# Attention without bias products; gate of the second feed-forward from x itself; third norm in groups of four tiles, its rows stored 8 tiles later

### What does this kernel compute?

```python
x = x + 0.5 * ffn(layernorm(x), Wg, W1, b1, W2, b2)
x = x + attn(layernorm(x), Wq, bq, Wk, bk, Wv, bv, Wo, bo)
x = x + 0.5 * ffn(layernorm(x), Wg, W1, b1, W2, b2)

def attn(x):                      # phi(z) = elu(z) + 1
    q, k, v = phi(x @ Wq.T + bq), phi(x @ Wk.T + bk), x @ Wv.T + bv
    numer = einsum(q, cumsum(k outer v)); denom = einsum(q, cumsum(k))
    return (numer / (denom + 1e-6)) @ Wo.T + bo

def ffn(x):
    logits = x @ Wg; top_w, top_i = top_k(logits, 2); w = softmax(top_w)
    return sum(w[e] * (gelu(x @ W1[e] + b1[e]) @ W2[e] + b2[e]) for e in the two chosen)
```

### Which lines change?

The host hands over the four attention matrices transposed and side by side, and the four biases in one row. TensorE folds them once, with a centring matrix (identity less 1/128): the projection uses centred weights, each with bias/128 added to every row, and 1.0 is added to the shift of the attention's norm, so that the product brings the bias along. The two-row bias products of each tile go, and so does VectorE's split of the biases. GpSimd adds `bo` to x, two tiles at a time. The gate of the second feed-forward takes the transpose of x itself and a centred Wg; the gap of the two logits is scaled by the norm's root later. The root and shift of the third norm are made for four tiles at a time; ScalarE writes tile i - 8 in step i, and the last eight tiles after the attention. The first part of the second ranking has 14 tiles in place of 12. The attention's loops are written out.

```diff
-            for k, w in enumerate((Wq, Wk, Wv, Wo)):
-                sp.dma_start(w_raw[:, k, :], w).then_inc(attn_in, 16)
...
+            sp.dma_start(w_attn[:, :], Wa).then_inc(attn_in, 16)
+            sp.dma_start(bias[:, :], ba).then_inc(attn_in, 16)
             for t in range(NT):
                 sp.dma_start(b2_rep[t * E:(t + 1) * E, :], b2).then_inc(b2_in, 16)
...
-        PARTS = (((0, NT // 2), (NT // 2, NT)), ((0, NT - CH), (NT - CH, NT)))
+        PARTS = (((0, NT // 2), (NT // 2, NT)), ((0, NT - 2), (NT - 2, NT)))
...
+                    for t in range(NT):
+                        sp.wait_ge(xn_ready, NT + t + 1)
+                        sp.wait_ge(xn_stored, 16 * (NC + t))
+                        sp.dma_start(rows[t], xn_ring[:, t % 2, :]).then_inc(xn_stored, 16)
...
+            def add_bo(j):
+                pool.wait_ge(xa_sb, 2 * j + 2)
+                x2 = x[:, 2 * j:2 * j + 2, :]
+                g.tensor_tensor(x2, x2, w_fold[:, QD:].unsqueeze(1).to_broadcast([P, 2, P]), ALU.add).then_inc(bo_added, 1)
+            for i in range(NT):
+                outer(i)
+                if i == 0:
+                    reciprocal_root(1, CH, NT)
+                    pool.wait_ge(fold_sb, 2)
+                if i % 2 == 0:
+                    add_bo(i // 2)
+                if i >= CH + 2 and i % CH == 2:
+                    ln3_moments(i // CH - 1)
+            ln3_moments(NC - 1)
...
+            def norm_3(t):
+                act.wait_ge(ln3_ready, t // CH + 1)
+                if t >= 2:
+                    act.wait_ge(xn_stored, 16 * (NC + t - 1))
+                s.activation(xn_ring[:, t % 2, :], x[:, t, :], ACT.Identity,
+                             bias=shift_3[:, t:t + 1], scale=rstd_3[:, t:t + 1]).then_inc(xn_ready, 1)
...
+            NORM_LAG = 2 * CH
+            for i in range(NT):
...
+                if i >= NORM_LAG:
+                    norm_3(i - NORM_LAG)
+            post(NT - 1)
+            for t in range(NT - 2, NT):
+                turned_3(t, xn_tail_bank(t))
+            for t in range(NT - NORM_LAG, NT):
+                norm_3(t)
             ffn(1)
...
+                v.tensor_scalar(shift[:, a:b], shift[:, a:b], 1.0, None, ALU.add).then_inc(shift_ready, 1)
...
+                    if f == 1 and k == 0:
+                        residual(NT - 1)
+                        moments(NT - 1)
                     dve.wait_ge(dve_step, steps[0])
                     link(v.tensor_reduce(rank[:, a:b, :], beats[:, a:b, :, :], AX.X, ALU.add))
...
+                mm(banks[:, 1, 0:E], center[:, :], wg[:, :], start=True, stop=True)
+                mm(banks[:, 7, 0:QD], per_feature[:, :], bias[:, 0:QD], start=True, stop=False)
+                mm(banks[:, 7, 0:QD], center[:, :], w_attn[:, 0:QD], start=False, stop=True)
+                mm(banks[:, 7, QD:], tri[0:1, :], bias[:, QD:], start=True, stop=True).then_inc(fold_ps, 1)
...
+            def turn_3(t, bank):
+                pe.wait_ge(x_attn, t + 1)
+                at_least(pe, xnT_sb, NC + t)
+                pe.transpose(bank, x[:, t, :], ident[:, :]).then_inc(xnT_ps, 1)
...
-                mm(qkv_bank, ones2[:, :], bias_2[:, 0:QD], start=True, stop=False)
                 pe.wait_ge(xaT_sb, i + 1)
-                mm(qkv_bank, xaT[:, r, :], wqkv, start=False, stop=True).then_inc(qkv_ps, 1)
+                mm(qkv_bank, xaT[:, i % 2, :], wqkv, start=True, stop=True).then_inc(qkv_ps, 1)
...
-                mm(proj_bank, ones2[:, :], bias_2[:, QD:], start=True, stop=False)
-                mm(proj_bank, mT[:, r, :], w_attn[:, 3, :], start=False, stop=True).then_inc(proj_ps, 1)
+                mm(proj_bank, mT[:, i % 2, :], w_attn[:, QD:], start=True, stop=True).then_inc(proj_ps, 1)
```

More of the change, by code:

```diff
@@ L92, in macaron_kernel @@
         wg = sb("wg", [P, E])
[L93 to L99, removed]
+        wg_mid = sb("wg_mid", [P, E])
+        w_attn = sb("w_attn", [P, QD + P])
+        bias = sb("bias", [1, QD + P])
+        w_fold = sb("w_fold", [P, QD + P])
         x = sb("x", [P, NT, P])
@@ L115, in macaron_kernel @@
         shift = sb("shift", [P, NT])
[L117 to L123, removed]
+        halves_3 = sb("halves_3", [P, CH, 2])
+        apart_3 = sb("apart_3", [P, CH])
+        apart_quarter_3 = sb("apart_quarter_3", [P, CH])
+        var_3 = sb("var_3", [P, CH])
+        halves_scale = sb("halves_scale", [P, CH, 2])
+        quarter = sb("quarter", [P, CH])
+        eps = sb("eps", [P, CH])
         rstd_3 = sb("rstd_3", [P, NT])
@@ L378, in _ @@
             g.memset(eps[:, :], LN_EPS).then_inc(const_step, 1)
-            pool.wait_ge(const_step, 14)
+            g.memset(center[:, :], -1.0 / D).then_inc(const_step, 1)
+            pool.wait_ge(const_step, 15)
+            g.affine_select(out=center[:, :], in_=center[:, :], compare_op=ALU.not_equal, fill=1.0 - 1.0 / D, base=0,
+                            pattern=[[-1, P]], channel_multiplier=1).then_inc(center_ready, 1)
             g.memset(vx[:, :, :, :], 1.0).then_inc(consts, 1)
@@ L421, in _, with outer @@
             reciprocal_root(0, 0, CH)
-            def outer(i, r):
+            def outer(i):
+                r = i % 2
                 pool.wait_ge(phi_sb, i + 1)
@@ L430, in outer @@
                 g.tensor_tensor(o4, k4, v4, ALU.mult).then_inc(kv_sb, 1)
[L432 to L465, removed]
+            def ln3_moments(b):
+                t = b * CH
+                pool.wait_ge(stats_ready, NT + t + CH)
+                at_least(pool, ln3_ready, b)
+                st = stats[:, t:t + CH, :]
+                g.tensor_tensor(halves_3[:, :, :], st[:, :, 1:3], st[:, :, 4:6], ALU.add).then_inc(ln3_step, 1)
+                g.tensor_tensor(apart_3[:, :], st[:, :, 1], st[:, :, 4], ALU.subtract).then_inc(ln3_step, 1)
+                pool.wait_ge(ln3_step, b * 7 + 2)
+                g.tensor_tensor(halves_3[:, :, :], halves_3[:, :, :], halves_scale[:, :, :], ALU.mult).then_inc(ln3_step, 1)
+                g.tensor_tensor(apart_quarter_3[:, :], apart_3[:, :], quarter[:, :], ALU.mult).then_inc(ln3_step, 1)
+                pool.wait_ge(ln3_step, b * 7 + 4)
+                g.tensor_tensor(apart_3[:, :], apart_3[:, :], apart_quarter_3[:, :], ALU.mult).then_inc(ln3_step, 1)
+                g.tensor_tensor(var_3[:, :], halves_3[:, :, 1], eps[:, :], ALU.add).then_inc(ln3_step, 1)
+                pool.wait_ge(ln3_step, b * 7 + 6)
+                g.tensor_tensor(var_3[:, :], var_3[:, :], apart_3[:, :], ALU.add).then_inc(ln3_step, 1)
+                pool.wait_ge(ln3_step, b * 7 + 7)
+                g.tensor_tensor(rstd_3[:, t:t + CH], var_3[:, :], minus_half[:, 0:CH], ALU.pow).then_inc(ln3_root, 1)
+                pool.wait_ge(ln3_root, b + 1)
+                g.tensor_tensor(shift_3[:, t:t + CH], halves_3[:, :, 0], rstd_3[:, t:t + CH], ALU.mult).then_inc(ln3_ready, 1)
@@ L530, in _, with turned_3, norm, pre @@
             ffn(0)
[L532 to L548, removed]
+            def norm_3(t):
[4 more added lines that the diff above has]
+                             bias=shift_3[:, t:t + 1], scale=rstd_3[:, t:t + 1]).then_inc(xn_ready, 1)
+            def turned_3(t, bank):
+                act.wait_ge(xnT_ps, NC + t + 1)
+                s.copy(xnT[:, (t % 2) * P:(t % 2 + 1) * P], bank).then_inc(xnT_sb, 1)
+            def norm(i):
+                if i == CH:
                     act.wait_ge(shift_ready, 2)
                 at_least(act, xa_ps, i - 1)
-                s.activation(xa[:, r, :], x[:, bass.ds(i, 1), :].rearrange("p a d -> p (a d)"), ACT.Identity,
-                             bias=shift[:, bass.ds(i, 1)], scale=rstd[:, bass.ds(i, 1)]).then_inc(xa_sb, 1)
-            def pre(i, r, gate=None):
+                s.activation(xa[:, i % 2, :], x[:, i, :], ACT.Identity,
+                             bias=shift[:, i:i + 1], scale=rstd[:, i:i + 1]).then_inc(xa_sb, 1)
+            def pre(i):
+                r = i % 2
                 act.wait_ge(xa_ps, i + 1)
@@ L569, in pre, with post @@
                 s.activation(expo[:, r, :], neg[:, r, :], ACT.Exp, scale=-1.0).then_inc(exp_sb, 1)
-            def post(i, r):
+            def post(i):
                 act.wait_ge(m_ps, i + 1)
                 at_least(act, proj_ps, i - 1)
-                s.copy(mT[:, r, :], m_bank).then_inc(mT_sb, 1)
+                s.copy(mT[:, i % 2, :], m_bank).then_inc(mT_sb, 1)
             act.wait_ge(consts, 14)
             act.wait_ge(shift_ready, 1)
-            norm(0, 0)
-            norm(1, 1)
@@ L580, in _ @@
[L580 to L586, removed]
+            norm(0)
+            norm(1)
+            pre(0)
+            pre(1)
+            norm(2)
+            NORM_LAG = 2 * CH
+            for i in range(NT):
                 act.wait_ge(qT_ps, i + 1)
                 at_least(act, inter_ps, i - 1)
[L589 to L596, removed]
-                else:
-                    turned_3(gate, r, xn_bank)
-                if not (known and i + 3 >= NT):
```

(164 more changed lines are left out.)

64 lines of the change are left out of this document (28 added, 36 removed).

### Where does the old version spend its time?

The page is one execution under the profiler, slowest core; times in us unless marked ns, Lnnn a source line. Parts: engine busy times, 40 slices in busy tenths (PEclk is TensorE's granted clock), DMA queues, the critical chain, the costliest instruction groups (busy, mean ns, idle before and its releaser), DMA issues. The chain is left out here.

```text
span 383.5 us, 8324 instructions
## 1 busy us (share of the span) xinstructions
PE 311.3 (81%) x1964; PEld 246.4 (64%) x1970; DVE 231.8 (60%) x622; ACT 123.1 (32%) x343; POOL 229.5 (60%) x301
## 2 busy tenths in 40 slices
PE   2865699888988894799999999567799999989940
PEld 1833489787877771366677776323688787878820
DVE  5899264334433447979888889698344343433456
ACT  2215343332332230324455553332343332332300
POOL 5127567777777760264655556527677777777720
PEclk9996699999999998789999999755999999999995
DMA  7530457655555517000000000002565555555347
GB/s 216 147 112 4 114 153 191 163 164 157 153 144 160 162 50 220 0 0 0 15 14 14 14 9 22 28 0 70 144 191 156 145 158 164 157 149 149 111 132 217
DMA packets 35361, 41.87 MB, mean 109 GB/s; under 512 B 4808, under 2 KB 21840, under 8 KB 35344
## 3 DMA queue, kind: packets, MB, share of 16 engines
q1 hardware_dynamic: 30352, 31.44, 29.2%
q0 software_dynamic: 4992, 10.23, 9.7%
HBM read 33.39 MB, written 8.26 MB: 109 GB/s over the span
## 5 line engine op out<-in xcount | busy, mean ns | idle before, releaser
L402 POOL DMA_INDIRECT xg<-xn_rows,src_row x78 | 75.9, 972 | 32.8 <-issue 22.3
L409 POOL DMA_INDIRECT y_rows<-y_tile,dst_row x78 | 76.8, 985 | 24.5 <-issue 21.4
L1014 PE MATMUL banks<-xgT,w1b 128*128 128x128 f32 x624 | 88.0, 285 | 1.8 <-DMA w1b<-in_W1b 0.9
L1023 PE MATMUL banks<-w,h_act 128*128 x624 | 87.5, 284 | 0.2
L753 DVE TENSOR_TENSOR h_pre<-banks,w1b 128x512 f32<-128x512 f32 x78 | 53.9, 691 | 55.8 <-PE banks L1014 52.4
L1014 PEld LDWEIGHTS banks<-xgT,w1b 128*128 128x128 f32 x624 | 77.8, 196 | 4.0 <-issue 1.3
L1023 PEld LDWEIGHTS banks<-w,h_act 128*128 128x128 f32 x624 | 75.5, 191 | 4.6 <-issue 1.1
L763 DVE COPY y_tile<-banks 128x128 f32<-128x128 f32 x78 | 22.7, 291 | 63.9 <-DMA y_rows<-y_tile,dst_row 57.3
L506 ACT COPY xgT<-banks 128x128 f32<-128x128 f32 x78 | 20.7, 265 | 126.1 <-PE banks L1033 124.8
L513 ACT ACTIVATE h_act<-h_pre 128x512 f32<-128x512 f32 x78 | 49.3, 632 | 5.4 <-DVE h_pre L753 5.4
L430 POOL TENSOR_TENSOR kv<-qk,vx 128x1024 f32<-128x1024 f32 x16 | 31.5, 1968 | 30.6 <-DVE qk L793 30.6
(11 more groups left out here) (181 smaller groups left out, 413.7 us busy)
## 6 DMA issues: line engine op xcount, KB each, us to landing
w1b<-in_W1b SPq DMA_DIRECT2D x78, 258.0 KB
y_back<-y_rows SPq DMA_DIRECT2D x16, 256.0 KB, 5.1
xg<-xn_rows,src_row POOLq DMA_INDIRECT x78
y_rows<-y_tile,dst_row POOLq DMA_INDIRECT x78
x<-in_L_attn_x SPq DMA_DIRECT2D x4, 256.0 KB, 3.9
xn_rows<-xn SPq DMA_DIRECT2D x4, 256.0 KB, 3.0
xn_rows<-xn_ring SPq DMA_DIRECT2D x16, 64.0 KB, 1.5
out<-x SPq DMA_DIRECT2D x4, 256.0 KB, 3.0
```

The lines of the kernel that those rows point to most:

```text
L402: g.indirect_dma_start(out=xg[:, n % RING, :], out_offset=None, in_=xn_rows[f][:, :], in_offset=bass.IndirectOffsetOnAxis(ap=src_row[:, n: ...
L409: g.indirect_dma_start(out=y_rows[f][:, :], out_offset=bass.IndirectOffsetOnAxis(ap=dst_row[:, i:i + 1], axis=0), in_=y_tile[:, i % RING, ...
L1014: last = mm(h_bank(q)[:, c * P:(c + 1) * P], w1b[:, q, c * P:(c + 1) * P], xgT[:, q, :], start=True, stop=True)
L1023: last = mm(y_bank(r), h_act[:, r, c * P:(c + 1) * P], w2[:, bass.ds(col + c * P, P)], start=(c == 0), stop=(c == FC - 1))
```

### How long did it take before?

| what | value |
|---|---|
| time, median of 3 runs (lowest to highest) | 384.39 us (383.88 to 384.56) |
| the profiled execution, its own time | 385.23 us |
| its span | 383.5 us |
| granted TensorE clock, mean | 0.925 |
| busy share: PE, DVE, ACT, POOL | 81%, 60%, 32%, 60% |
| attention, by the timeline | about 160 to 242.4 us |
| routing of the second layer | 242.4 to about 266 us |
| store of a ring tile, issue to landing, median | 1.5 us |

### What was expected?

In the attention VectorE and TensorE were taken to run neck and neck, with VectorE alone setting the pace after the change. 384.4 - 4.2 (attention) - 0.7 (tail) + 0.2 (start) gave about 379.7 us, range 376.8 to 382.8.

### What happened to the run time?

The edit saved 1.1% of the run time.

The changed kernel took 379.87 us (median of 4 runs, 378.69 to 381.29), the kernel before 384.23 us beside it. The ratio is 0.9888 with a 95% interval of 0.9849 to 0.9927: about 1.1% faster. The profiled execution took 379.24 us, with a span of 377.5 us against 383.5 us before.

A forecast was written before the change was run, and what follows sets the result against it.

The forecast's parts named there:

- The main cause: Attention: two bias products per tile, 0.44 and 0.32 us busy, leave TensorE, more than VectorE's wait, so VectorE alone sets the pace.
- The attention: Some 14 steady tiles gain 5.2 us; 1 us goes back to GpSimd, leaving about 4.2 us.
- The new pace: Steady attention tiles: VectorE alone sets the pace, at 4.97 - 0.37 = 4.6 us a tile.
- GpSimd's price: Attention: four-tile moments and the add of bo follow one outer product and can delay the next, costing 1 us.
- The mis-sized term: Routing behind the attention: 2.7 us gained by VectorE's ranking, about 2 us lost through ScalarE, net gain 0.7 us.
- The gain: Second ranking: VectorE's idle 1.41 us goes and its first part begins about 1.5 us earlier, together 2.7 us.
- The loss: After the attention: ScalarE writes its last normed tile 10.7 us after the first, roughly 5 us late; about 2 us come back.
- The room of 2.6 us: Second routing: ScalarE's work of 3.03 us and the step behind it had some 2.6 us in hand before TensorE.
- The start: Start of the kernel: later b2 loads may cost VectorE some tenths, 0.2 us in the sum; removed bias split off the path.
- The prediction's strongest way to slower: Stores 2.5 us apart, ScalarE holding the table 7 us, attention gaining only 2 us: about 387 us; slower 0.08.

### Why was the prediction right, and one of its terms was not?

The forecast was 379.7 us with a range of 376.8 to 382.8; measured were 379.87. What carries it was read rightly. The sizes of the parts were less right, and their errors cancel.

**The main cause** is TensorE's time in the attention. Before, TensorE set the pace, 4.97 us a tile with VectorE waiting for its prefix products in every steady tile; without the two bias products undisturbed tiles take 4.37 us, VectorE's own length. With only the cost of those two products put back, on zeros, the changed kernel took 383.7 us, as long as the kernel before, and its steady tiles 4.97 to 5.07 us. The loops written out in the kernel before, alone, left the pace at 4.98 us. The prediction's reading of who waits for whom was right; that the total came within 0.2 us of the forecast is luck. Of the 0.6 us between 4.97 and 4.37, 0.37 are VectorE's wait for TensorE and some 0.18, by estimate from these waits, the loops' own cost; the change with its loops left in place was not run.

**The attention: 5.2 us forecast, 1 us of it given back to GpSimd, 4.2 us net.** From the second product to the last the attention fell from 68.4 to 64.4 us, 4.0 us, but gross and price were both too small. Fourteen tiles at 4.37 us would be 61.2 us, 7.2 us less; 3.2 us of that were given back.
- The new pace was taken as 4.97 less VectorE's mean wait of 0.37, 4.6 us. That keeps the loop's own cost in VectorE's list, and the loops are written out in the change. The kernel before with its loops written out shows the same 4.98 us and a wait of 0.55 us in every steady tile, which gives 4.43.
- GpSimd's price was named and guessed at. Outer product 1.97 us, add of `bo` 0.73 and the norm's chain 2.9 stand in one step, 5.46 us from one outer product to the next. At the old pace it costs nothing: with the two products' cost put back the same step is 5.45 us long and VectorE's tiles stay at 4.97 to 5.07 us, because outer products then begin about 5.5 us before their use, where 4.3 are enough. At the new pace nothing is in hand, and the step costs 1.07 us, three times. With the add and the chain in different steps those tiles fell to the common pace, and the kernel took 377.3 us.
- Not in the sum was the first tile: there the first add of `bo` stands between a root of 12 columns (2.27 us) and the second outer product, and puts the second prefix product off by 0.6 us.

**The mis-sized term: the routing behind the attention, a net gain of 0.7 us.** It gave 2.5 us, the largest miss. The gain was to come from a ranking that no longer waits for the third norm of the last tiles, the loss from ScalarE, which writes the last eight normed tiles only after the attention, each behind a store, and so comes late to its part of the row table.
- The gain was put at 2.7 us and was 3.3. VectorE begins to rank 2.2 us earlier relative to the end of the attention, where 1.5 were forecast, and its wait of 1.41 us for the last logits is gone; ranking 14 tiles first, with the last tile's residual in between, takes 0.3 us of that back. When only the last tile's transpose was made to wait for the third norm, the whole of it was lost: 12.65 us from `merged` to `lo_f`, where the kernel before has 12.73 and the changed one 9.43, and 383.9 us in all.
- The loss was put at 2 us and was 0.77. ScalarE wrote its eight tiles in 10.0 us, not 10.7 (the stores follow one another at 1.58 us), and was 3.9 us late, not 5. The room of 2.6 us was read rightly, but 3.1 us were hidden, since with ScalarE late TensorE has fewer products left behind it (12 in 0.96 us in place of 16 in 1.55). Each number was off by little, but the loss is the difference of two of them, so it was off by more than half. With a ring of eight tiles in place of two the loss vanished (9.68 us from `lo_f` to the row table, as before).

**The start**: 0.2 us were forecast for `b2` loads that come later, behind the attention's weights. The first row table came 0.49 us later, but that is not shown to be the change's doing. VectorE is held by GpSimd's product of `b2` in every kernel, and that product starts at 17.87 us in the kernel before, at 18.29 in the same kernel with its loops written out, where the loads are as before, and at 18.30 to 19.41 in the kernels with the later loads. The row table comes at 37.29 and 37.74 us with the old order, and at 37.67 to 38.23 with the new one.

**The prediction's strongest way to slower** needed stores 2.5 us apart and GpSimd at the old pace. The stores kept to 1.58 us; GpSimd did set the pace, but in four tiles only.

Summed from the traces, the attention (-4.0), its first tile (+0.6) and the routing (-2.5) give 5.9 us; the measured difference of 4.4 us has an interval of 2.8 to 5.8. Where the rest went is not settled: the start and the stretches with the experts vary from one profile to the next, the latter by up to 3.9 us with the same instructions.

### What carries over to other kernels?

When an engine waits a little for another in every step of a loop, the gain from speeding up the other is that wait, plus whatever the loop itself costs the waiting engine if the loop is written out too. The next limit then lies close by: before shortening the step, add up for every other engine the work of its fullest step, not of the mean one, compare that with the new pace, and look how long before its use each result is made; GpSimd's fullest step, 5.46 us, cost nothing at a pace of about 5 us, where its results had 1.2 us in hand, and 1.07 us at a pace of 4.37, where they had none. A loss that is the difference of a delay and some room in hand should be given a wide range of its own.

### What did the runs show of the hardware?

**VectorE held by GpSimd for the length of an instruction.** The timeline of the changed kernel's first ranking:

```profile
19.30 0.18 DVE L651 TENSOR_TENSOR beats<-logit 128x32 f32<-128x32 f32 x1
...
19.41 3.68 POOL L379 TENSOR_TENSOR b_blk<-b_rep,tile_mask 128x2048 f32<-128x2048 f32 x1 [12.97 <-DMA b_rep<-in_L_ffn_b]
19.51 3.61 DVE L651 TENSOR_TENSOR beats<-logit 128x24 f32<-128x24 f32 x1
```

The same kind of comparison took 0.18 us, and then 3.61 us when it started just behind a GpSimd product; both ended at 23.1 us. An add of two operands in on-chip memory took 1.85 us beside an outer product of 2.00 us, where 0.34 us is usual (line 794, at 159.33 us). `prod`, which has only one operand there and reads the other from TensorE's banks, takes 1.36 us with an outer product beside it (at 206.04 us) and 1.36 us in the last tile, with none. The Trainium skill, page "SBUF — State Buffer", section "SBUF: two separate sides", has a port pair shared by the two engines that one of them holds for a whole instruction, against VectorE instructions with two inputs in that memory or in a two-port mode; the trace agrees with the first kind, and cannot tell the second. In the kernel with the spread work a small VectorE instruction, 16 columns wide, took 1.20 us in the first tile, beside an outer product that began there later than usual against `prod`:

```profile
166.58 1.96 POOL L427 TENSOR_TENSOR kv<-qk,vx 128x1024 f32<-128x1024 f32 x1
...
167.38 1.20 DVE L864 TENSOR_SCALAR den<-nd 128x16 f32<-128x16 f32 x1
```

It takes 0.16 us elsewhere, and it ended with the outer product. So an outer product that slips from under `prod` and the reduction can hold VectorE's small instructions. Here that cost no time: VectorE waited 0.71 us for the next prefix products all the same. The instruction has one input; whether it ran in a two-port mode the trace does not show.

**A granted clock that fell after a wait of 1.65 us, or did not.** With the gate waiting for the norm, TensorE waited 1.65 us for the last outer product, and the first group of prefix products behind it took 2.71 us; in the changed kernel and in the one with the ring of eight it waited 1.67 us there and they took 1.56 us. Busy times by stretch of the first (the last columns are granted clock, DMA share, GB/s):

```profile
226.00:230.00 4.00, 2.40 (x16) 1.94 (x14) 3.93 (x9) 1.08 (x4) 3.69 (x7) 1.00 0.09 27
230.00:234.00 4.00, 3.94 (x11) 2.57 (x11) 1.04 (x7) 0.00 (x0) 0.00 (x1) 0.57 0.04 10
```

A mean of 0.57 says that most of the stretch ran at 1.2 in place of 2.4 GHz. That tile took 7.11 us in place of 5.44. TensorE had been busy for 2.40 us of the 4 us before the fall, and in the changed kernel for 2.46 us of 228 to 232 us, where the clock stayed at 1.00. So about the same wait was followed by the lower clock in one profiled execution and not in two others; that the wait brought it about is not shown.

**The spread of equal instructions.** 25 runs of the kernel before on one chip lay between 380.85 and 386.49 us, and from the second row table to the last add the seven profiled kernels, whose instructions there are the same but for one small multiply, took 113.9 to 117.8 us. Differences of one or two us between these kernels can be read only stretch by stretch.
